# Wider score units for two blocks of keys, another step order, and matrix turns in the last batch's waits

## The edit

Steps of the first two blocks of keys keep two units of two heads. Steps of the last two blocks (256 and 128 columns a head) put all four heads in one unit, so 512 or 256 columns in each half of one `wide` tile, with one exp instead of two; semaphore counts follow. The list `ORDER` is written anew. In `drain0` and `drain1`, TensorE turns the identity matrix into the accumulator bank, which is no longer used then, a fixed number of times ahead of named steps of stage B: 23 turns in `drain0`, 134 in `drain1`.

```diff
@@ -172,7 +172,9 @@
             MAX_UNITS += [(qb, h, per) for h in range(0, H, 2 * per)]
 
         MAX_UNITS = [u for half in range(2) for u in MAX_UNITS if u[1] // (H // 2) == half]
-        ST_UNITS = [(g, kb, pr) for g in range(NG) for kb in range(NT) for pr in range(2)]
+
+        ST_PAIRS = [((0,), (1,)) if kb < NT // 2 else ((0, 1),) for _ in range(NG) for kb in range(NT)]
+        ST_FIRST = [sum(len(pairs) for pairs in ST_PAIRS[:st]) for st in range(NG * NT + 1)]
 
 
 
@@ -203,21 +205,21 @@
             return [("P", "max", u) for u in range(lo, hi)]
 
         ORDER = steps_of(
-            "Ast.0 Ahide.0 Bproj.0 Nload_p Aload_ctx Bln2_stat.0 Ast.1 Bproj.1 Ahide.1 Fnew Bln2_stat.1 "
-            "Ffin_stat.0 Bln2_rstd Apv.0 Ast.2 Pln1T Ahide.2 Ffin_rstd Apv.1 Ast.3 Bln2_norm Ahide.3 Ffin_stat.1 "
-            "Bv2 Bln2T Apv.2 Ast.4 Ahide.4 Ffin_norm Bq2.0 Ffinish.0 Apv.3 Anorm.0 Ffinish.1 Ast.5 Ahide.5 Bmax2.0 "
-            "Apv.4 Bmax2.1 Ast.6 Ahide.6 Ffinish.2 Apv.5 Bmax2.2 Ast.7 Ahide.7 Apv.6 Bmax2.3 Ffinish.3 Ast.8 "
-            "Bsplit2 Ahide.8 Pq Apv.7 Anorm.1 Ast.9 Ahide.9 Bnegm2 BtokT Apv.8 Bst2.0 Bst2.1 Pk Ast.10 Bpv2.0 "
-            "Bpv2.1 Ahide.10 Bst2.2 Pstack0 Bst2.3 Apv.9 Ast.11 Ahide.11 Pprepare Bnorm2.0 Apv.10 Bnorm2.1 "
-            "Bnorm2.2 Bpv2.2 Bnorm2.3 Ast.12 Pload_rest Ahide.12 Bbias_b Apv.11 Anorm.2 Bpv2.3 Ast.13 Ahide.13 "
-            "Aprepare.1 Bproj2.0 Bproj2.1 Bln3_stat.0 Apv.12 Ast.14 Ahide.14 Apv.13 Bln3_stat.1 Bln3_rstd Ast.15 "
-            "Ahide.15 Pmax.0 Bln3_norm Pmax.1 Apv.14 Bbias_c Apv.15 Anorm.3 Btable_gelu Pv.0 Bln3T Pmax.2 Pmax.3 "
-            "Pv.1 Bff1.0 Bff1.1 Pmax.4 Pstack1 Pmax.5 Bff1.2 Bpsn_rstd Bff1.3 Pmax.6 Pmax.7 Bff1.4 Bff1.5 Pmax.8 "
-            "Pmax.9 Bff1.6 Bff1.7 Pmax.10 Btable_exp Bff2.0 Bpsn_stat.0 Pmax.11 Pmax.12 Bff2.1 Pmax.13 Pmax.14 "
-            "Bff2.2 Pmax.15 Bpsn_stat.1 Pmax.16 Bpsn_stat.2 Bff2.3 Bpsn_stat.3 Bpsn_norm BxT Broute Btok Pmax.17 "
-            "Pmax.18 BrouteT Pmax.19 Binn_stat.0 Binn_norm BpsnT Brouted Bra.0 Pmax.20 Pmax.21 Binn_rstd Bra.1 "
-            "BinnT Brb.0 Brb.1 Psplit ActxT Bu.0 Nln1_stat.0 Bu.1 Nln1_stat.1 Nln1_stat.2 Aload_x Nln1_stat.3 "
-            "Nln1_norm Pnegm Bn.0 Bn.1 Abias_a Ak2 Aready Nln1_rstd ")
+            "Ast.0 Ahide.0 Aload_ctx Bproj.0 Nload_p Ast.1 Ahide.1 Bln2_stat.0 Bproj.1 Fnew Bln2_stat.1 Apv.0 "
+            "Bln2_rstd Ffin_stat.0 Ast.2 Pln1T Ahide.2 Ffin_rstd Apv.1 Bv2 Ast.3 Bln2_norm Ahide.3 Ffin_stat.1 "
+            "Bln2T Apv.2 Ast.4 Bq2.0 Ffin_norm Ffinish.0 Apv.3 Anorm.0 Ast.5 Ahide.4 Bmax2.0 Ahide.5 Apv.4 Bmax2.1 "
+            "Ast.6 Ffinish.1 Ahide.6 Ffinish.2 Ast.7 Apv.5 Bmax2.2 Ahide.7 Apv.6 Bmax2.3 Ffinish.3 Ast.8 Bsplit2 "
+            "Pq Apv.7 Anorm.1 Ahide.8 Ast.9 Ahide.9 Bnegm2 BtokT Ast.10 Apv.8 Bst2.0 Bst2.1 Ahide.10 Bst2.2 Pk "
+            "Bpv2.0 Bpv2.1 Pstack0 Bst2.3 Ast.11 Ahide.11 Apv.9 Pprepare Pload_rest Bnorm2.0 Ast.12 Bnorm2.1 "
+            "Bnorm2.2 Bpv2.2 Bnorm2.3 Bbias_b Ahide.12 Apv.10 Apv.11 Bpv2.3 Ast.13 Ahide.13 Anorm.2 Bproj2.0 "
+            "Bln3_stat.0 Aprepare.1 Bproj2.1 Apv.12 Bln3_rstd Ast.14 Ahide.14 Apv.13 Bln3_stat.1 Ast.15 Pmax.0 "
+            "Pmax.1 Apv.14 Ahide.15 Bbias_c Bln3_norm Apv.15 Anorm.3 Btable_gelu Pv.0 Bln3T Pmax.2 Pmax.3 Pv.1 "
+            "Bff1.0 Bff1.1 Pmax.4 Pstack1 Pmax.5 Bff1.2 Bff1.3 Bpsn_rstd Pmax.6 Pmax.7 Bff1.4 Bff1.5 Pmax.8 Pmax.9 "
+            "Bff1.6 Bff1.7 Pmax.10 Btable_exp Bff2.0 Pmax.11 Bpsn_stat.0 Pmax.12 Bff2.1 Pmax.13 Pmax.14 Bff2.2 "
+            "Pmax.15 Pmax.16 Bpsn_stat.1 Bpsn_stat.2 Bff2.3 Bpsn_stat.3 Bpsn_norm BxT Broute Btok Pmax.17 Pmax.18 "
+            "BrouteT Pmax.19 Binn_stat.0 Binn_norm BpsnT Brouted Bra.0 Pmax.20 Bra.1 Pmax.21 Binn_rstd BinnT Brb.0 "
+            "Brb.1 Psplit ActxT Nln1_stat.0 Bu.0 Nln1_stat.1 Bu.1 Aload_x Nln1_stat.2 Nln1_stat.3 Nln1_norm Pnegm "
+            "Bn.0 Bn.1 Ak2 Abias_a Nln1_rstd Aready ")
 
         NORM = steps_of("Nln1_stat.0 Nln1_stat.1 Nln1_stat.2 Nln1_stat.3 Nln1_rstd Nln1_norm")
         ORDERS = {"fillx": steps_of("Nload_p") + NORM, "fill0": steps_of("Pln1T Nload_p Pq Pk Pprepare.0 Pstack0 Pstack1 Pload_rest Pv.0 Pv.1") + NORM
@@ -229,6 +231,16 @@
 
 
 
+
+        FILLERS = {"drain0": {"ff1.0": 10, "routeT.0": 13},
+                   "drain1": {"proj.0": 4, "ln2T.0": 13, "q2.0": 5, "max2.0": 4, "max2.1": 5, "max2.2": 5, "max2.3": 5, "negm2.0": 5,
+                              "st2.0": 4, "pv2.0": 8, "pv2.2": 8, "proj2.0": 17, "ln3T.0": 28, "ff1.0": 10, "routeT.0": 13}}
+        for phase, counts in FILLERS.items():
+            ORDERS[phase] = []
+            for step in ORDER:
+                if step[0] == "B" and f"{step[1]}.{step[2]}" in counts:
+                    ORDERS[phase].append(("B", "busy", counts[f"{step[1]}.{step[2]}"]))
+                ORDERS[phase].append(step)
         AHEAD = {"N": 4, "P": 3, "A": 2, "B": 1, "F": 0}
 
         PHASES = {"fillx": (-4, "N"), "fill0": (-3, "PN"), "fill1": (-2, "APN"), "fill2": (-1, "BAPN"), "loop": (0, "FBAPN"),
@@ -265,7 +277,7 @@
             ("tokT_done", NF), ("tok_done", 1),
             ("max_done", len(MAX_UNITS)), ("nm_hi_done", 1), ("nm_lo_done", 1), ("nmT_done", 1),
             ("max_stacked", 64),
-            ("exp_done", len(ST_UNITS)), ("hidden", NS), ("pv_used", NG * NT),
+            ("exp_done", ST_FIRST[-1]), ("hidden", NS), ("pv_used", NG * NT),
             ("pv_turned", NG), ("sum_inv", NG), ("pv_divided", NG), ("att_done", NG // 2), ("x1_done", 2),
             ("q2_done", NF),
             ("max2_done", 2 * NT), ("nm2_hi_done", 1), ("nm2_lo_done", 1), ("nmT2_done", 1),
@@ -323,7 +335,7 @@
         ACC_OF["ctxT", 0] = [(("ctxT", 0), ("ctxT_done", 1))]
         ACC_OF["ra", 0] = [(("r", 0), ("tr_done", 1))]
         WIDE_OF = {("max", u): [(("max", u), ("max_done", u + 1))] for u in range(len(MAX_UNITS))}
-        WIDE_OF.update({("st", st): [(("st", u), ("exp_done", u + 1)) for u in (2 * st, 2 * st + 1)]
+        WIDE_OF.update({("st", st): [(("st", u), ("exp_done", u + 1)) for u in range(ST_FIRST[st], ST_FIRST[st + 1])]
                         for st in range(NS)})
         WIDE_OF.update({("st2", u): [(("st2", u), ("exp2_done", u + 1))] for u in range(NP // 2)})
 
@@ -532,7 +544,7 @@
                 def step(b, _):
 
                     if now.phase != "fill0":
-                        sp.wait_ge(S["exp_done"], n("exp_done", b, (half - 1) * len(ST_UNITS) // 2))
+                        sp.wait_ge(S["exp_done"], n("exp_done", b, (half - 1) * ST_FIRST[-1] // 2))
                     stack(b, "q", half, d_q, Q_SLOTS, q_st)
                     stack(b, "k", half, d_k, K_SLOTS, k_st)
                 return step
@@ -633,7 +645,7 @@
 
 
                 kb = st % NT
-                pool.wait_ge(S["exp_done"], n("exp_done", b, 2 * st + 2))
+                pool.wait_ge(S["exp_done"], n("exp_done", b, ST_FIRST[st + 1]))
                 block = probs[:, st % 2, :, kb * P:kb * P + P]
                 pool.affine_select(out=block, in_=block, compare_op=ALU.is_ge, fill=0.0, base=0,
                                    pattern=[[0, HG], [1, P]], channel_multiplier=-1).then_inc(S["hidden"], 1)
@@ -721,12 +733,14 @@
 
             def exps(b, st):
                 kb = st % NT
-                for pr in range(2):
-                    ps = full(act, now, ("st", 2 * st + pr))
-
-                    if st >= 2:
-                        act.wait_ge(S["pv_used"], n("pv_used", b, st - 1))
-                    act.activation(probs[:, st % 2, 2 * pr:2 * pr + 2, kb * P:T], ps[:, :, 0:T - kb * P], ACT.Exp,
+                w = T - kb * P
+                if st >= 2:
+                    act.wait_ge(S["pv_used"], n("pv_used", b, st - 1))
+                for u, pairs in enumerate(ST_PAIRS[st], ST_FIRST[st]):
+                    ps = full(act, now, ("st", u))
+                    heads = probs[:, st % 2, 2 * pairs[0]:2 * pairs[-1] + 2, kb * P:T]
+                    act.activation(heads.rearrange("p (r i) t -> p r i t", i=2),
+                                   ps[:, :, 0:len(pairs) * w].rearrange("p i (r t) -> p r i t", t=w), ACT.Exp,
                                    scale=ATT_SCALE).then_inc(S["exp_done"], 1)
 
             def exps2(b, u):
@@ -1109,6 +1123,13 @@
                     last.then_inc(filled(now, (use, 0)), 1)
                 return step
 
+            def keep_busy(b, count):
+
+
+                pe.wait_ge(S["pv_turned"], B * NG)
+                for _ in range(count):
+                    pe.transpose(acc[0][:, 0:P], ident[:, :], ident[:, :])
+
             def scores(b, u):
 
                 if u % (len(MAX_UNITS) // 2) == 0:
@@ -1163,13 +1184,14 @@
                 g, kb = st // NT, st % NT
                 if st == 0:
                     pe.wait_ge(S["max_stacked"], n("max_stacked", b, 64))
-                for pr in range(2):
-                    u = 2 * st + pr
+                w = T - kb * P
+                for u, pairs in enumerate(ST_PAIRS[st], ST_FIRST[st]):
```

(11 more changed lines are left out.)

## The program it belongs to

```python
x = x + self_attn(layer_norm(x, g1, b1))            # causal, 16 heads, softmax
x = x + cross_attn(layer_norm(x, g2, b2), cond)     # 64 context rows
h = layer_norm(x, g3, b3)
x = x + gelu(h @ Wff1 + bff1) @ Wff2 + bff2         # hidden width 1024
tok = input_tokens @ W_proj + b_proj                # second layer: x is prev_states
attn = softmax(x @ tok.T / sqrt(D))
routed = attn @ tok
concat = [ln(x), ln(routed)]
u, r = sigmoid(concat @ W_u + b_u), sigmoid(concat @ W_r + b_r)
cand = tanh([r * ln(x), ln(routed)] @ W_n + b_n)
out = ln((1 - u) * x + u * cand)
```

## Where the time went without the edit

| | |
|---|---|
| median of three runs | 2303.3 us (2297.93 to 2305.05) |
| the profiled execution's own time | 2301.56 us |
| its span | 2299.8 us |
| TensorE busy | 2120.0 us, 92% |
| VectorE busy | 1424.2 us, 62% |
| ScalarE busy | 1004.6 us, 44% |
| GpSimd busy | 515.5 us, 22% |
| share of TensorE in the chain that ended last | 81% |
| mean granted TensorE clock | 0.959 |

### One profiled run, no edit

The page is one execution under the profiler, slowest core; times in us unless marked ns, Lnnn a source line. Parts: engine busy times, 40 slices in busy tenths (PEclk is TensorE's granted clock), DMA queues, the critical chain, the costliest instruction groups (busy, mean ns, idle before and its releaser), DMA issues.

```text
span 2299.8 us, 33181 instructions
## 1 busy us (share of the span) xinstructions
PE 2120.0 (92%) x12740; PEld 1281.0 (56%) x12740; DVE 1424.2 (62%) x2828; ACT 1004.6 (44%) x1683; POOL 515.5 (22%) x719
## 2 busy tenths in 40 slices
PE   4789999999999999999999999999999999998876
PEld 2345647565565756556474655647565565745453
DVE  4366667576665757666575766657565675755433
ACT  1325354454535454353544535354453535445232
POOL 1112131311313121131313213131311412132201
PEclk8679999999999999999999999999998999999987
DMA  6413021120302112030210303021120302100000
GB/s 185 127 40 92 11 85 38 40 74 22 101 11 85 38 40 74 22 101 10 85 38 25 89 13 111 10 86 38 38 77 11 108 14 70 44 13 2 18 1 10
DMA packets 82461, 120.48 MB, mean 52 GB/s; under 512 B 15360, under 2 KB 38080, under 8 KB 82304
## 3 DMA queue, kind: packets, MB, share of 16 engines
q1 hardware_dynamic: 80000, 109.96, 16.4%
q0 software_dynamic: 2304, 8.39, 1.0%
HBM read 75.32 MB, written 41.94 MB: 51 GB/s over the span
## 4 chain that ended last, share of the span: by engine, by line
PE 81%; DVE 10%; ACT 4%; issue 2%; POOL 1%; SPq 1%; DMA 0%; DVEq 0%; ACTq 0%; POOLq 0%
PE bank L1302 11%; PE bank L1070 8%; PE acc L1183 6%; PE bank L1235 6%; PE bank L1222 5%; PE wide L1125 5%; PE wide L1171 4%; PE bank L1058 4%; PE bank L1250 3%; PE wide L1194 3%; PE bank L1210 3%; PE bank L1240 3%; PE bank L1254 3%; PE bank L1251 3%; PE bank L1146 2%; PE bank L1079 2%
## 5 line engine op out<-in xcount | busy, mean ns | idle before, releaser
L729 ACT ACTIVATE probs<-wide 128x1024 f32<-128x1024 f32 (+3 forms) x512 | 334.9, 702 | 230.9 <-PE wide L1171 224.4
L893 DVE TENSOR_REDUCE negm<-wide 128x2 f32<-128x768 f32 (+3 forms) x352 | 382.6, 1118 | 30.6 <-PE wide L1133 28.3
L638 POOL TENSOR_SCALAR_AFFINE_SELECT probs<-probs 128x512 f32<-128x512 f32 x256 | 168.9, 660 | 716.5 <-ACT probs L729 714.6
L607 POOL TENSOR_TENSOR rstd<-ve,neg_half 128x4 f32<-128x4 f32 x96 | 97.4, 1015 | 1022.4 <-DVE ve L850 1020.8
L1125 PE MATMUL wide<-k_st,q_st 48*128 48x128 f32 (+3 forms) x1024 | 187.7, 412 | 26.2 <-DVE negm L893 12.1
L1183 PE MATMUL acc<-probs,v_sa 128*32 128x512 f32 (+3 forms) x2048 | 191.9, 450 | 2.7 <-POOL probs L638 2.6
L1171 PE MATMUL wide<-q_st,k_st 50*128 50x512 f32 (+3 forms) x1024 | 169.8, 384 | 13.3 <-DMA q_st<-nmT 5.2
L1171 PEld LDWEIGHTS wide<-q_st,k_st 50*128 50x128 f32 x1024 | 90.3, 187 | 141.6 <-issue 81.2
L1250 PE MATMUL bank<-wff_hi,gT_hi 128*128 128x256 f32 x512 | 149.3, 292 | 0.0
L1125 PEld LDWEIGHTS wide<-k_st,q_st 48*128 48x128 f32 x1024 | 98.0, 200 | 85.0 <-issue 41.4
L1254 PE MATMUL bank<-wff_hi,gT_lo 128*128 128x256 f32 x512 | 142.9, 279 | 0.0
(11 more groups left out here) (164 smaller groups left out, 4210.7 us busy)
## 6 DMA issues: line engine op xcount, KB each, us to landing
q_st<-d_q SPq DMA_DIRECT2D x192, 128.0 KB, 3.2
k_st<-d_k SPq DMA_DIRECT2D x192, 128.0 KB, 3.5
d_q<-parts SPq DMA_DIRECT2D x64, 256.0 KB, 2.8
d_k<-parts SPq DMA_DIRECT2D x64, 256.0 KB, 2.0
x_ln<-in_x_dram SPq DMA_DIRECT2D x16, 512.0 KB, 4.1
xs<-in_x_dram SPq DMA_DIRECT2D x16, 512.0 KB, 3.8
out_dram<-gates POOLq DMA_DIRECT2D x16, 512.0 KB, 3.5
gates<-in_L_xattn_Wff_dram SPq DMA_DIRECT2D x2, 1024.0 KB, 6.6
```

Of the source, the lines that this page charges most:

```text
L638: pool.affine_select(out=block, in_=block, compare_op=ALU.is_ge, fill=0.0, base=0, pattern=[[0, HG], [1, P]], channel_multiplier=-1).then_ ...
L729: act.activation(probs[:, st % 2, 2 * pr:2 * pr + 2, kb * P:T], ps[:, :, 0:T - kb * P], ACT.Exp, scale=ATT_SCALE).then_inc(S["exp_done"], 1)
L893: dve.tensor_reduce(negm[:, qb, h:h + 2 * per].rearrange("p (m e) -> p e m", e=2), ps[:, :, 0:per * w].rearrange("p a (h w) -> p a h w", w ...
```

## On the chip

The kernel now needs 1.3% less time.

The changed kernel takes 2272.76 us (2271.66 to 2275.67), the kernel before 2303.64 us on the same occasion; the ratio is 0.9869, with a 95% interval of [0.9855, 0.9883]. 13 us were forecast, and the time lies within the range given.

A forecast was written before the change was run, and what follows sets the result against it. TensorE was taken to bound the kernel, so only idle or lower-clock time could go. Loop 5 us plus last batch 9 us minus 2 us for delays gave 12 us: 2290 us, range 2268 to 2308.

The forecast's parts named there:

- the loop: Rounds before the tail: wider units and new order together save 0.4 us a batch over 13 batches, 5 us.
- The last batch: From 2150 to 2250 us: turns fill TensorE's waits and raise the clock; 9 us come back, less 2 us of delay.
- 134 turns of 280 ns: In the tail: 37.5 us of work against some 20 us idle and as much in the rest; overruns cost 2 us.
- The units: On ScalarE: one exp for two saves about 1.4 us of ScalarE a batch, worth about 0.3 us a batch.
- The order: In each batch: the new order can touch the other 5 us and gains only a tenth of a us.
- The feared opposite case: In 13 batches: the order opens one more 1.5 us wait each, 20 us, ending at 2313 us; chance of slower 0.11.
- full clock: In a steady stretch of 140 us: TensorE is busy 134.59 us at full clock, some 5 us idle.

## Looking back

### Why the prediction was right in direction and too small

The measured outcome is 30 us (2303.64 to 2272.76 us): about 22 us from the wide units and the new order together, and about 8 us from the turns in the last batch. With the turns taken out the changed kernel takes 2279.45 us (ratio 0.9905); with the turns put alone on the old kernel it takes 2293.78 us (ratio 0.9967). The step that failed is the loop: the prediction gave order and units 0.4 us a batch, 5 us in all, and put time at the lower clock inside the loop at nothing.

The last batch: the prediction took 9 us less 2 us from the turns, since the clock was 0.86 and 0.84 in the 100 us from 2150 us on. For the turns this step holds. The difference of the two ratios with and without turns is 0.0036 or 8 us, the turns alone give 7.6 us, and in the profiles with turns the clock in the same 100 us is 0.97 to 1.00. One number in the step was wrong: 134 turns of 280 ns were taken for 37.5 us of work. 280 ns is the time from start to end of one. The row that it was read from has 24 of them in 3.4 us, 141 ns each, and in a row 157 of them took 20.6 us in one run and 22.1 us in the changed kernel. So the turns were much less work than feared; what they overran their waits by was not measured.

The loop, with order and units, is the term that was mis-sized: 5 us forecast, about 22 us measured. Three things in it:

- The units were taken to be worth 0.3 us a batch, as TensorE waits little for exps. Alone they shorten a round by 0.24 us (133.51 to 133.27) and the time by no more than can be measured (2299.15 us, ratio 0.9989, interval to 1.001). Right, though ScalarE's busy time fell by 0.8 us a batch where 1.4 were counted.
- The order was taken to add a tenth of a us a batch to that, as a term by itself and with no row behind the tenth. It isn't a term by itself. Alone it makes a round 136.69 us and the kernel 1.9% slower (2345.17 us): its score steps stand where ScalarE has not yet emptied the two `wide` tiles, 14 us of waits in four rounds. With one unit for four heads there are fewer tiles to turn over, those waits shrink to 2.4 us, and then what the order gives is left: the output projection of the cross attention waits 3.1 us for VectorE's division in four rounds, for 5.4 us. Together a round takes 132.81 us, 0.7 us less, which is 9 us of the 22. Neither part can be priced without the other. The feared opposite case, an order that costs 1.5 us a round, was real, but for the order without the units; by the prediction's own terms it would have ended near 2316 us (20 + 2 - 9 us more than 2303), not at the 2313 us given, and either lies above the range, which ends at 2308 us.
- The loop was taken to run at full clock, from one stretch of 140 us that had 1.00. Other stretches of 140 us of the same kernel had 0.95 to 0.98. Four of 13 rounds of the profiled execution were 1.7 to 4.4 us longer than the others, 12.5 us in all, with 10 us or more at 1.2 GHz just behind the routing scores in three of them. In the changed kernel without turns these long stretches are gone, and the mean clock of its executions rises from 0.9591 to 0.9647. Seven turns of the identity in the 1.1 us wait ahead of the routing scores take the long stretches out of the old kernel, too, with order and units as before, and give 4.4 us (2297.25 us, ratio 0.9981). So this cost was there and hangs on what TensorE does in that place. The Trainium skill has something near it on the page "TensorE: Matmul & The Clock Gate", section "A second HAM failure mode: psum-queue depth-cycling": in a bf16 kernel with 512 columns, short idle times between groups of matmuls came often enough that the clock went to and fro between its levels. The trace here agrees in kind only: one wait of 1.1 us, in a stretch of 10 us in which TensorE is 8.9 us busy, is followed by the lower clock in three of 13 rounds and not in the others.

What stays open is a good part of the 22 us. They are read from times, and rounds can be read only from profiled executions. There the 13 rounds of the changed kernel without turns are 17.9 us shorter than before: 9 us as 0.7 us in every round, and 9 us as long rounds that are gone. The first store came 1.6 us later and the last two rounds took as long as before (228.6 us for 228.5), so this execution is 16 us shorter in all. The other 6 us stand in no trace: it took 2285.41 us, 6 us more than the median of its four. Its rounds add up to only 3 us more than 13 undisturbed ones, so if those are as long in the other executions, at least half of the 6 us lies in the filling or the emptying, and it is not excluded that order and units shorten the last batch, too. In the changed kernel, whose last two rounds are 13.3 us shorter than before, the same question is open: the turns alone made them 9.1 us shorter.

Of the 9 us of long rounds, 4 us are shown to come back when the wait is filled. It is not shown why the new kernel has no long stretch at the routing scores, where its steps stand in the same order and the same wait of 1.1 us is left. Neither the units alone nor the order alone had one in its profiled execution. For the units that execution was the fastest of ten, which spread over 18 us at a mean clock of 0.958, so it says little.

### What to carry to other kernels

Price an order of steps together with the buffers that it runs on: the same list cost 1.9% with two PSUM tiles in every step and, with one tile in half of the steps, was part of a gain of 0.95% (2279.45 us for 2302.16), so a change of both is one term of the sum and not two. Read the clock of every round before calling a loop steady; a store per batch gives the rounds, and those that are some us too long are the place to look. Where TensorE bounds the kernel and has to wait anyway, work that is thrown away can pay, counted at the spacing of such instructions in a row and not at the length of one.

### What the runs showed of the hardware

The clock of TensorE fell to 1.2 GHz inside a loop in which TensorE is 96% busy (134.59 of 140 us), in some rounds and not in others of the same program. The falls of 10 us and more came at one place, after a wait of 1.1 us with small matmuls around it, and cost 3.1 to 4.4 us in a round. Seven 128 x 128 turns in that wait kept it at 2.4 GHz there in all 13 rounds, without making a round longer (133.51 us with and without). In the old kernel's two emptying rounds 157 turns took it from 0.86 and 0.84 to 1.00 in the same 100 us.

How much the executions of one kernel differ goes with this clock: 2298.5 us at a mean clock of 0.963 to 2311.4 us at 0.953 for the kernel before, while the changed kernel's six lie within 4 us, at 0.971 to 0.974.
